# A graph network's first layer: own products added to x early, from a ring of four PSUM banks

**Profiler page.** One profiled execution on the slowest core, in us unless ns is written; L12 is line 12 of the kernel. 1 busy time (PEld: TensorE's weight loads), 2 busy tenths in 40 slices (PEclk: granted clock), 3 DMA queues, 4 the chain that ended last, 5 costly groups with the idle time before them and its releaser, 6 DMA issues. The chain is left out here.

```text
span 4201.9 us, 62752 instructions
## 1 busy us (share of the span) xinstructions
PE 3245.1 (77%) x10704; PEld 1857.3 (44%) x10705; DVE 2839.7 (68%) x7709; ACT 1504.0 (36%) x4137; POOL 2690.9 (64%) x2872
## 2 busy tenths in 40 slices
PE   3889996777777777657777777776977888888887
PEld 2554443444444444334444444444744443344443
DVE  8586545666666666667887888888955555555555
ACT  5423332222222222266777777776610000000000
POOL 0541115777777777677777777774057777777776
PEclk9989998887888887867777677677977677776767
DMA  2234443333333333344444444442133333333333
GB/s 96 93 122 157 161 160 120 110 111 112 110 112 112 110 111 112 97 138 132 138 132 137 138 131 138 138 132 77 42 96 110 110 111 110 111 111 109 111 110 99
DMA packets 201757, 490.36 MB, mean 117 GB/s; under 512 B 53712, under 2 KB 93382, under 8 KB 201598
## 3 DMA queue, kind: packets, MB, share of 16 engines
q0 software_dynamic: 133568, 366.25, 28.9%
q1 hardware_dynamic: 68030, 122.52, 8.1%
HBM read 407.91 MB, written 86.00 MB: 118 GB/s over the span
## 5 line engine op out<-in xcount | busy, mean ns | idle before, releaser
L1813 DVE TENSOR_TENSOR b_sums<-b_sums,a_ps 128x256 f32 x1764 | 741.6, 420 | 563.7 <-PE a_ps L1820 548.5
L1779 POOL DMA_INDIRECT Hh<-rel_t,a_r_idx x882 | 838.0, 950 | 324.9 <-issue 237.3
L1779 POOL DMA_INDIRECT a_G<-m_t,a_r_idx x882 | 838.0, 950 | 303.8 <-issue 246.5
L1379 POOL DMA_INDIRECT Hh<-z_t,at_r_idx x882 | 837.2, 949 | 270.1 <-issue 253.8
L1820 PE MATMUL a_ps<-a_G,a_S 128*128 128x256 f32 x1764 | 811.0, 567 | 209.4 <-DVE a_S L1805 84.9
L1820 PE MATMUL a_ps<-Hh,a_S 128*128 128x256 f32 x1764 | 695.0, 494 | 306.4 <-issue 119.3
L1693 PE MATMUL at_ps<-Hh,at_S 128*128 128x260 f32 x1764 | 767.6, 563 | 171.3 <-DVE b_sums L1523 111.8
L1820 PEld LDWEIGHTS a_ps<-a_G,a_S 128*128 128x128 f32 x1764 | 377.9, 259 | 612.3 <-DVE a_S L1805 279.7
L1820 PEld LDWEIGHTS a_ps<-Hh,a_S 128*128 128x128 f32 x1764 | 335.9, 228 | 615.9 <-issue 265.2
L1693 PEld LDWEIGHTS at_ps<-Hh,at_S 128*128 128x128 f32 x1764 | 367.6, 257 | 328.0 <-DVE Hh L1513 109.5
L1523 DVE TENSOR_TENSOR b_sums<-b_sums,at_ps 128x260 f32 x882 | 373.7, 424 | 117.9 <-DVE b_sums L1523 46.0
(11 more groups left out here) (382 smaller groups left out, 3817.5 us busy)
## 6 DMA issues: line engine op xcount, KB each, us to landing
rel_t<-t_o SPq DMA_DIRECT2D x98, 512.0 KB, 2.6
at_drow<-item_ldst_d SPq DMA_DIRECT2D x49, 576.0 KB
Hh<-rel_t,a_r_idx POOLq DMA_INDIRECT x882, 2.7
Hh<-z_t,at_r_idx POOLq DMA_INDIRECT x882
a_G<-m_t,a_r_idx POOLq DMA_INDIRECT x882, 2.7
z_t<-a_o SPq DMA_DIRECT2D x49, 132.0 KB, 1.9
h_d<-Hh SPq DMA_DIRECT2D x5, 1280.0 KB, 5.2
m_t<-t_o SPq DMA_DIRECT2D x49, 128.0 KB, 1.7
```

Source lines behind the costliest of these rows:

```text
L1379: pool.indirect_dma_start(out=G[:, b, k, :], out_offset=None, in_=env["z_t"][:, :], in_offset=bass.IndirectOffsetOnAxis(ap=r_idx[:, b, k:k ...
L1779: pool.indirect_dma_start(out=self.G[:, k, :], out_offset=None, in_=self.table[:, :], in_offset=bass.IndirectOffsetOnAxis(ap=self.r_idx[:, ...
L1813: v.tensor_tensor(to, to, self.ps[k % NS][:, :], ALU.add).then_inc(self.added, 1)
```

**Starting point.**

| what | value |
| --- | --- |
| median of three runs | 4201.65 us (4200.47 to 4201.66) |
| the profiled execution's own time, and its span | 4203.68 us, 4201.9 us |
| busy share of the span: TensorE, VectorE, ScalarE, GpSimd | 77%, 68%, 36%, 64% |
| idle of VectorE just before its first five looks | 9.86, 2.87, 11.59, 11.93 and 2.82 us |
| one tile's rows on VectorE near 280 us | 0.41 (L439), 0.42 (L440) and 0.43 us (L442), next tile after 1.24 us |
| four products 128x256 on TensorE | 1.13 us; 2.05 us right after an idle time of 11.50 us (at 210.8 us) |
| granted TensorE clock, 141 to 198 us and 210 to 250 us | 1.00 and 0.78 |

**Reference program.**

```python
N, E, D = 6250, 106250, 256
h = jnp.maximum(_layernorm(x, axis=-1), 0.0)
# layer 0 (the change is here)
agg = jnp.zeros_like(h).at[dst].set(h[src])      # per node, the row of its last edge
x = x + (jnp.concatenate((h, agg), axis=-1) @ L0_gnn_W.T + L0_gnn_b)
# layers 1 to 3 follow, each on relu(layernorm(x)): relational means, attention, message passing
```

**Change tried.** The own products go to a ring of four PSUM banks (two further banks are reused). VectorE adds them to x directly, in the groups 0-11, 12-18, 19-31, 32-43 and 44-48, one group ahead of each of its first five looks. ScalarE's copies of them are gone, and so it normalizes all tiles first. The own steps start at step 24 instead of 19. Later VectorE adds an aggregated product to x in one operation.

```diff
-STEP_BIAS, STEP_PACK, STEP_MEANS, STEP_SCALES, STEP_OWN = 3, 6, 9, 17, 19
+STEP_BIAS, STEP_PACK, STEP_MEANS, STEP_SCALES, STEP_OWN = 3, 6, 9, 17, 24
-FIRST, EACH, PUT, FINDS = 14, 6, 10, 5
+PUT, FINDS, OWN = 10, 5, (0, 12, 19, 32, 44, RT)
...
+        pr = [psO[0], psO[1], pw, pp[0]]
...
+                def add_own(t):
+                    x = tile_of(X, t)
+                    v.wait_ge(own_products, t + 1)
+                    v.tensor_tensor(x, x, pr[t % 4][:, 0:D], ALU.add).then_inc(own_done, 1)
+
                 def add_rows(t):
-                    u, x = t % 2, tile_of(X, t)
+                    x = tile_of(X, t)
                     v.wait_ge(products, t + 1)
-                    chain(v.tensor_tensor(res[:, u, :], psO[u][:, 0:D], tile_of(Hh, t), ALU.add))
-                    v.tensor_tensor(x, x, res[:, u, :], ALU.add).then_inc(added, 1)
+                    v.wait_ge(own_done, RT)
+                    v.tensor_tensor(x, x, pr[t % 4][:, 0:D], ALU.add).then_inc(added, 1)
                     v.wait_ge(added, t + 1)
                     v.bn_stats(tile_of(env["stats"], t), x).then_inc(st1, 1)
...
                 for n in range(FINDS):
+                    for t in range(OWN[n], OWN[n + 1]):
+                        add_own(t)
                     find(n, *batches[n])
...
-                def own_rows(t):
-                    act.wait_ge(own_products, t + 1)
-                    act.wait_ge(put[t // PUT], 16)
-                    act.copy(tile_of(Hh, t), psO[t % 2][:, 0:D]).then_inc(own_done, 1)
...
-                for t in range(FIRST):
+                for t in range(NT):
                     own_norm(t)
                 for t in range(RT):
                     own_copy(t)
-                    if t > 0:
-                        own_rows(t - 1)
-                    for k in range(FIRST + EACH * t, min(FIRST + EACH * (t + 1), NT)):
-                        own_norm(k)
-                own_rows(RT - 1)
...
-                    wait(pe, own_done, t - 1)
-                    pe.matmul(psO[t % 2][:, 0:D], one[:, :], bias3[:, :], start=True, stop=False)
+                    wait(pe, own_done, t - 3)
+                    pe.matmul(pr[t % 4][:, 0:D], one[:, :], bias3[:, :], start=True, stop=False)
...
-                    wait(pe, added, t - 1)
+                    wait(pe, added, t - 3)
```

More of the change, by code:

```diff
@@ L220, in last_edges @@
         ag = scratch(AG * D).rearrange("p (k d) -> p k d", d=D)
-        res = scratch(2 * D).rearrange("p (u d) -> p u d", u=2)
+        pr = [psO[0], psO[1], pw, pp[0]]
         ld, rd, unit, link, cst, cv, tr, dv, cols = (ph.sem(n) for n in (
@@ L533, in own_step @@
                     pe.wait_ge(own_copied, t + 1)
-                    wait(pe, own_done, t - 1)
-                    pe.matmul(psO[t % 2][:, 0:D], one[:, :], bias3[:, :], start=True, stop=False)
+                    wait(pe, own_done, t - 3)
+                    pe.matmul(pr[t % 4][:, 0:D], one[:, :], bias3[:, :], start=True, stop=False)
                     for k in range(2):
-                        last = pe.matmul(psO[t % 2][:, 0:D], rowsT[:, t % 2, k, :], wT[:, k, :], start=False,
+                        last = pe.matmul(pr[t % 4][:, 0:D], rowsT[:, t % 2, k, :], wT[:, k, :], start=False,
                                          stop=(k == 1))
@@ L569, in _ @@
                     pe.wait_ge(copied, t + 1)
-                    wait(pe, added, t - 1)
+                    wait(pe, added, t - 3)
                     for k in range(2):
-                        last = pe.matmul(psO[t % 2][:, 0:D], rowsT[:, t % 2, k, :], wT[:, 2 + k, :], start=(k == 0),
+                        last = pe.matmul(pr[t % 4][:, 0:D], rowsT[:, t % 2, k, :], wT[:, 2 + k, :], start=(k == 0),
                                          stop=(k == 1))
```

**Estimate beforehand.** VectorE bounds the last stretch before, TensorE after. Last look near 240 us plus 31 x 1.08 us, an add and statistics give 275.4 against 287.1 us: 11.7 us gained, less about 1 us, so 4191.0 us, range 4187.5 to 4196.5 us.

**Outcome.** The kernel needs nearly the same time, 0.19% less.

The changed kernel takes 4194.9 us (median of 19 runs, 4191.28 to 4197.37) against 4203.16 us for the kernel before (19 runs beside them). The ratio is 0.9981, with a 95% interval of 0.9974 to 0.9988: 8.3 us less, a gain just under 0.2%. The profiled execution has a span of 4192.5 us against 4201.9 us.

What follows compares the result with a forecast made beforehand.

Steps and rivals of the forecast that it cites:

- VectorE is the limit before, TensorE after: Layer's last stretch: a tile costs VectorE 1.24 us before, about 0.8 us after; TensorE then delivers one each 1.08 us.
- The 49 adds fit into VectorE's waits between looks: VectorE's first five looks: 49 adds of about 0.4 us go into 39 us of waiting.
- TensorE idles some 5 us after the search for the chunks: Before the fifth own product: TensorE waits some 5 us for a bank that VectorE frees at about 141.8 us.
- the first look slips to about 156 us: VectorE's first look: starts near 156 instead of 151.2 us.
- The cost of the restart: TensorE after its idle time of some 5 us: restarts at the lower clock, priced at 2.4 us.
- A second drop of the clock: Looks 5 to 7: forecast only stalls of TensorE of about 2 us each, with no lower clock priced.
- The sum: Layer's end: own products 213.7 us, last look near 240 us, then 31 x 1.08 us, an add and statistics: 275.4 us.
- The waits for a bank during the first looks: Own products during four looks of 5.6 us, each just longer than four banks last: 0.6 us added per look.
- The gathers set no end: GpSimd's gathers slip by 3.6 us, last rows land near 272 us; they allow an end at about 274.5 us.
- The 1 us allowed for contention: Whole change: about 1 us taken off the 11.7 us gain for contention.
- The way to a slower kernel: Own tiles: stalls keep TensorE's clock low, half cost 1.2 us more each, 26 us, about 4217 us; slower 0.04.

**Why the prediction was right, and which steps of it missed.**

**The main cause.** The change makes the kernel 8.3 us faster (4194.9 against 4203.16 us, ratio 0.9981, interval 0.9974 to 0.9988) because one of VectorE's three operations per tile left the stretch in which VectorE set the end of the layer. With that add alone moved ahead of VectorE's first five looks (a look is its search for the last edges of seven tiles and takes about 5.6 us; there are seven), with two banks and ScalarE's copies as before, the kernel gains 10.2 us. The ring of four banks alone gains 5.9 us, and the two together 16.0 us. Of these the change gives back 7.7 us, nearly half. Most of that comes from VectorE emptying the banks of the own products: with ScalarE emptying them, and the own products as late as in the change, the gain is 14.8 us. Keeping TensorE's clock up in its first wait brings back 3.9 us (below); what makes up the rest was not separated by a run.

**VectorE is the limit before, TensorE after: right.** Before, a tile's rows cost VectorE 1.24 us. After, it waits 0.20 us for TensorE before each add near the end, and tiles follow at 1.09 us, where the prediction had 1.08 us. A tile whose product is ready costs VectorE 0.78 us, forecast as 0.8 us. The Trainium skill, "VectorE: DVE Perf Modes", the section on the perf-mode tier table, says that a `tensor_tensor` on f32 runs at its basic rate whether its operands lie in SBUF or PSUM. The trace agrees: the add that reads PSUM takes 0.42 us at the median, as the one between SBUF tiles did before.

**The 49 adds fit into VectorE's waits between looks: right for the adds themselves.** With the four banks, the moved add and ScalarE's copies, the first five looks still waited 6.04, 1.35, 6.78, 6.51 and 1.31 us for their data. In the changed kernel they waited for none of it, as the own products came too late.

**TensorE idles some 5 us after the search for the chunks: right; the first look slips to about 156 us: 2.5 us short.** The wait was 4.95 us. The look began at 156.43 us, but the traced execution ran 2.1 us ahead of the one before from its start, by an earlier arrival of the bias; on the time scale of the forecast the look began at 158.5 us. The next point holds most of the miss.

**The cost of the restart: mis-sized.** TensorE was to start again at the lower clock after that wait, and the prediction priced this at 2.4 us. Measured are 4.5 us: four own tiles took 10.42 us where 5.96 us is the pace at the higher clock, with a granted clock of 0.52 from 140 to 150 us. The first of these tiles came 2.75 us apart, not 1.49 us, and 2.4 us is the price of just two of them. The changed kernel with 11 further matmuls in the wait kept the clock up (1.00 from 140 to 150 us) and started the first look 4.4 us earlier. It took 4189.8 us, 12.2 us less than the kernel before, where the change took 8.3 us less. The Trainium skill, "TensorE: Matmul & The Clock Gate", Part 1, says that the array is throttled by default, that activity releases it, and that its idle and its busy state are 1.2 and 2.4 GHz. The traces agree with it: four products take 2.08 us or 1.13 us.

**A second drop of the clock: left out of the sum.** The prediction had TensorE stall about 2 us behind each of the last three looks, and priced no lower clock there. It stalled 1.24, 3.42 and 2.38 us, and behind the 3.42 us it fell to the lower clock: three tiles took 5.0 us (230.88 to 235.88) instead of 3.3 us. About 1.1 us of this reached the end. From the start of the sixth look to that of the seventh the change took 12.11 us (224.55 to 236.66). The kernel with the four banks, the moved add and ScalarE's copies, whose restart there was at the higher clock, took 11.04 us (216.38 to 227.42). The tiles between the fifth and the sixth look were paced by VectorE's 0.78 us, since four products lay ready. So TensorE had products in hand when the sixth look began, and stood still the longer.

**The sum: its terms don't add up to the times it names.** On the forecast's time scale (2.1 us later than the trace) the last statistics ended at 279.2 us, 3.8 us after the 275.4 us of the sum. The own products ended at 215.7 us instead of 213.7 us, mostly by the restart. From there to the end of the last look it took 28.9 us, where the sum went from 213.7 to 240 us, 26.3 us. Yet three looks of 5.6 us and 14 tiles of 0.8 us, its own prices, are 28.0 us: 1.7 us are missing from that sum, which the prediction does not write out, and the rest is the second drop. From the last look to the end it took 34.6 us. The sum had 35.4 us, where its own terms, 31 x 1.08 us, an add and statistics, are 34.3 us. So the slips of 1.7 us too little and some 1 us too much largely cancelled, by luck.

**The waits for a bank during the first looks: about right.** Forecast were 0.6 us for each of four looks, 2.4 us in all; the pace broke by 0.35 to 0.63 us, 1.9 us in all.

**The gathers set no end: right.** The last gather was issued by 268.8 us, with the last statistics at 276.7 us. The gathers slipped by 3.3 us on the forecast's time scale, forecast as 3.6 us. The 1 us allowed for contention has no row behind it: the last stretch ran at 1.09 us a tile without a gap.

**The way to a slower kernel did not happen.** It needed the lower clock to last over half of the own tiles; it lasted four. The forecast of 4191.0 us was 3.9 us too low but within its range of 4187.5 to 4196.5 us. Of the 3.9 us, 1.5 us is the kernel before, which took 4203.16 us beside the change and 4201.65 us when the forecast was made; 2.4 us is the gain, 8.3 instead of 10.7 us. The chance of 0.76 went to a gain of over 0.2%, and the gain came out just under that.

**What to carry to other kernels.**

Before an operation is removed, look at what else it was doing: here the copies removed from ScalarE, which was busy for just 24.7 of the 57 us from 141 to 198 us, were what set PSUM banks free in time, and moving that duty to VectorE, which is away for 5.6 us in each look, cost 6.5 of the 16.0 us to be had (a gain of 14.8 us with ScalarE's copies against 8.3 us without). Price a wait of TensorE by the wait and by the tiles that run at the lower clock behind it, one term each. And shift two traces onto a row that both share before subtracting ends.

**What the runs showed of the hardware.**

Whether TensorE keeps its clock over a wait of 2 to 4 us can't be told from the wait's length in these traces. With the four banks, the moved add and ScalarE's copies it kept the clock over 3.23 us: the next four products took 1.10 us. After 2.38 us they took 1.10 us in the changed kernel, and 2.04 us in the changed kernel with 18 further matmuls in TensorE's first wait. That one restart moved the end of the layer: from the end of the last look to the last statistics it took 35.7 us with the 18 matmuls (240.83 to 276.52) and 34.1 us in the changed kernel (242.52 to 276.66). So the kernel with the 18 matmuls ended its last look 1.5 us earlier than the changed one, counted from the first row that waits for the bias (29.06 and 29.20 us), and yet had its last statistics at the same distance from it, 247.46 us.

Two gains that looked as if they would overlap, the banks (5.9 us) and the moved add (10.2 us), added up to the 16.0 us of both, within the noise; by the traces they are 5.4, 9.9 and 15.8 us. The banks still had waits to shorten with the add moved. Behind the last two looks TensorE waited 4.55 us each time with two banks and restarted at the lower clock (2.05 us for four products); with four banks it waited 2.39 and 3.23 us and restarted at the higher (1.10 us).
